# New PSUM banks for the fourth query head, a moved up product, and a new order of work on every engine

### What does this kernel compute?

```python
x = x + tanh(g_xattn) * xattn(layernorm(x), ctx, mask, rms_scale, q_w, kv_w, out_w)
x = x + tanh(g_ffn) * ffn(layernorm(x), router_w, lora_down, lora_up)

def xattn(x, mem, mask, rms_scale, q_w, kv_w, out_w):
    xn, mn = rmsnorm(x, rms_scale), rmsnorm(mem, rms_scale)
    q, k, v = project(xn, q_w), *project(mn, kv_w)
    q, k = rope(q, S + pos) * HEAD_DIM ** -0.5, rope(k, pos)
    p = softmax(where(mask, q @ k.T, MASK_FILL))
    return (p @ v) @ out_w

def ffn(x, router_w, down, up):
    gates = softmax(top2(x[:, 0, :] @ router_w.T))   # one row of gates for each batch
    return x + einsum("bler,ehr,be->blh", einsum("blh,erh->bler", x, down), up, gates)
```

### Which lines change?

1. Fourth query head of each chunk: its projection goes to bank ob, and in TensorE's list it stands ahead of `q_read(n + 3)`. The second and fourth up products of a chunk go to qb instead of ob.
2. The fourth up product of a chunk stands after the next chunk's first transposes; VectorE's last two additions of a chunk (`final`) go with it.
3. Router: its two small products use the banks of the transposes, tp0 and tp1, instead of ob. In the last chunk it stands earlier.
4. Loop order: ScalarE and VectorE take the next chunk's first softmax ahead of its second query; many others move by a place or two.
5. Opening: the loads, the projections and the low parts are ordered anew. The low parts of `wq[1]`'s second half, `wdn`, `wup` and `wo` go from VectorE to GpSimd, and ScalarE scales `wo` in place before it copies it. 20 warming transposes after the first query are gone. `out_down` is done in two halves between the first heads, in bank db. The low half of the first context goes in part to VectorE.

The diff, cut to its core (sync, GpSimd, ScalarE, VectorE, TensorE in this order):

```diff
         def q_bank(n):
-            return ob if n in (1, 3) else qb
+
+            return ob if n % NH == 3 or (n % 2 == 1 and n < 8) else qb
 
         def keys_next(c):
 
             return c % 2 == 0 and c + 2 < N
 
         def up_bank(c, t):
-            return (tp[0], tp[1], enc, db)[t] if c == N - 1 else (db, ob)[t % 2]
+            if c == N - 1:
+                return (tp[0], tp[1], enc, db)[t]
+            if c == N - 2 and t >= 2:
+                return (ob, lg[:, 0:512])[t - 2]
+            return (db, qb)[t % 2]
...
             load_dims(0)
+            load_token_half(0, 0)
             load(raw_kv, kv_w, "kv_in")
+            load(raw_q[:, 1], q_w[:, 1], "q_in1")
...
+            def wq_second_low():
+                for k in range(KC):
+                    pool.wait_ge(s["wq_hi"], 4 + k + 1)
+                    pool.tensor_tensor(wq[1][:, k, GK:2 * GK], raw_q[:, 1, k, :], wq[0][:, k, GK:2 * GK].bitcast(F32),
+                                       ALU.subtract).then_inc(s["wq_ok"], 1)
+
+            def down_up_low():
+                pool.wait_ge(s["wdn_hi"], 1)
+                pool.tensor_tensor(wdn[1][:, :, :], wd32[:, :, :], wdn[0][:, :, :].bitcast(F32), ALU.subtract)\
+                    .then_inc(s["wdn_ok"], 1)
+                pool.wait_ge(s["wup_hi"], 1)
+                pool.tensor_tensor(wup[1][:, :], raw_up, wup[0][:, :].bitcast(F32), ALU.subtract).then_inc(s["wup_ok"], 1)
+
+            def out_low(heads):
+                for h in heads:
+                    pool.wait_ge(s["wo_hi"], h + 1)
+                    pool.tensor_tensor(wo[1][:, h, :], raw_o[:, h, :], wo[0][:, h, :].bitcast(F32), ALU.subtract)\
+                        .then_inc(s["wo_ok"], 1)
...
-                ctx_low(0, True)
+                ctx_low(0, True, (0,))
+                q_sine(0)
                 ctx_scale(0)
-                query(0)
+                q_sum(0)
                 ln1_scale(0, 0)
+                wq_second_low()
                 ln1_scale(0, 1)
                 query(1)
                 normalize(0)
+                query(2)
                 x_low(1, 1, (0, 1))
                 normalize(1)
-                query(2)
-                x_low(1, 1, (2,))
                 query(3)
-                x_low(1, 1, (3,))
+                x_low(1, 1, (2, 3))
                 normalize(2)
+                down_up_low()
                 query(4)
                 normalize(3)
...
+                out_low(range(NH))
                 query(7)
                 for c in range(1, N):
                     i, n = 4 * c, 4 * (c + 1)
                     last, odd = c == N - 1, c % 2 == 1
-                    if not last:
-                        x_low(c + 1, (c + 1) % 2, (0, 1))
                     normalize(i + 1)
                     if not last:
-                        x_low(c + 1, (c + 1) % 2, (2, 3))
+                        x_low(c + 1, (c + 1) % 2, range(KC))
 
                     ln2_scale(c - 1, 0)
                     normalize(i + 2)
@@ -488,8 +521,10 @@
                     if not last:
                         query(n)
 
+                    if last:
+                        router_rank(c // 2)
                     normalize(i + 3)
-                    if odd:
+                    if odd and not last:
                         router_rank(c // 2)
                     if not last:
                         ln1_scale(c + 1, 0)
...
-            def out_high():
+            def out_high(heads):
                 act.wait_ge(s["wo_in"], 16)
-                for h in range(NH):
-                    copy(wo[0][:, h, :], raw_o[:, h, :], "wo_hi", t12[:, 0:1])
+                for h in heads:
+                    copy(raw_o[:, h, :], raw_o[:, h, :], "wo_scaled", t12[:, 0:1])
+                for h in heads:
+                    act.wait_ge(s["wo_scaled"], h + 1)
+                    copy(wo[0][:, h, :], raw_o[:, h, :], "wo_hi")
...
                 swap_halves(0)
+                wq_high(1)
                 q_high(0)
-                v_high(0, v[0][0])
+                x_high(1, 1, (0, 1))
                 k_high(0, kT[0][0][:, :])
                 swap_halves(1)
+                v_high(0, v[0][0])
+                q_high(1)
+                exps(0)
+                swap_halves(2)
                 gates()
-                exps(0)
-                q_high(1)
-                wq_high(1)
-                x_high(1, 1, (0, 1))
                 exps(1)
                 tp_high(0)
-                x_high(1, 1, (2, 3))
-                swap_halves(2)
-                e_high(0, "pv_full", 1)
-                tp_high(1)
                 q_high(2)
                 swap_halves(3)
-                down_up_high()
+                x_high(1, 1, (2, 3))
                 exps(2)
                 q_high(3)
+                tp_high(1)
+                e_high(0, "pv_full", 1)
+                down_up_high()
+                exps(3)
                 e_high(1, "pv_full", 2)
                 swap_halves(4)
-                exps(3)
+                out_down_high()
                 tp_high(2)
                 q_high(4)
+                e_high(2, "pv_full", 3)
                 swap_halves(5)
-                e_high(2, "pv_full", 3)
-                out_high()
                 exps(4)
                 tp_high(3)
+                ctx_high(1, False)
                 q_high(5)
-                ctx_high(1, False)
                 swap_halves(6)
+                e_high(3, "pv_full", 4)
+                out_high((0, 1))
                 v_high(1, v[1][0])
-                e_high(3, "pv_full", 4)
                 q_high(6)
                 swap_halves(7)
-                k_high(1, kT[1][0][:, :])
-                out_down_high()
+                out_high((2, 3))
                 for c in range(1, N):
                     i, n, u = 4 * c, 4 * (c + 1), c // 2 + 1
                     last, odd = c == N - 1, c % 2 == 1
                     tp_high(i)
+                    if c == 1:
+                        k_high(1, kT[1][0][:, :])
+                    else:
+                        q_high(i + 2)
+                    exps(i + 1)
                     q_high(i + 3)
                     if not last:
                         x_high(c + 1, (c + 1) % 2, range(KC))
-                    exps(i + 1)
-                    e_high(i, "pv_full", i + 1)
                     if not odd:
                         d_high(c - 1)
+                    e_high(i, "pv_full", i + 1)
...
+                    if last:
+                        y_high(c // 2)
                     tp_high(i + 2)
                     if not last:
                         q_high(n)
-                    if odd:
+                    if odd and not last:
                         y_high(c // 2)
                     exps(i + 3)
                     if not last:
@@ -731,26 +778,26 @@
                     affine(c - 1, 0)
                     if odd:
                         router_exp(c // 2)
+                    if last:
+                        d_high(c - 1)
                     e_high(i + 2, "pv_full", i + 3)
                     affine(c - 1, 1)
 
                     tp_high(i + 3)
-                    if odd:
+                    if odd and not last:
                         d_high(c - 1)
                     if keys_next(c):
                         v_high(u, v[u % 2][0])
-                    if not last:
-                        q_high(n + 1)
-                        exps(n)
                     if keys_next(c):
                         k_high(u, kT[u % 2][0][:, :])
                     if not last:
+                        exps(n)
                         swap_halves(n + 2)
+                        q_high(n + 1)
+                    e_high(i + 3, "pv_full", i + 4)
                     affine(c - 1, 2)
                     affine(c - 1, 3)
-                    e_high(i + 3, "pv_full", i + 4)
                     if not last:
-                        q_high(n + 2)
                         swap_halves(n + 3)
...
-                k_low(1, kT[1][1][:, :], kT[1][0][:, :])
-                out_down_low()
+                v_low(1, v[1][1], v[1][0])
                 router_weights()
                 for c in range(1, N):
                     i, n, u = 4 * c, 4 * (c + 1), c // 2 + 1
                     last, odd = c == N - 1, c % 2 == 1
+                    if c > 1:
+                        final(c - 2, 2)
                     tp_low(i)
+                    if c > 1:
+                        final(c - 2, 3)
+                    minima(i + 1)
+                    if c == 1:
+                        k_low(1, kT[1][1][:, :], kT[1][0][:, :])
+                    else:
+                        q_low(i + 2)
+                    inverses(i + 1)
                     q_low(i + 3)
-                    minima(i + 1)
-                    inverses(i + 1)
-                    e_low(i)
                     if not odd:
                         d_low(c - 1)
+                    e_low(i)
                     residual(c - 1, 0)
```

(189 more changed lines are left out.)

140 lines of the change are left out of this document (65 added, 75 removed).

### What did one profiled run look like?

How to read it: one execution, slowest core, us unless ns; L and a number is a source line. 1 busy time by engine, 2 the same in 40 slices (tenths; PEclk the granted TensorE clock), 3 DMA queues, 4 the chain that set the end, 5 groups by cost and what they waited for, 6 DMA issues and landing times.

```text
span 503.5 us, 6796 instructions
## 1 busy us (share of the span) xinstructions
PE 431.9 (86%) x2177; PEld 357.0 (71%) x2177; DVE 307.7 (61%) x806; ACT 241.6 (48%) x569; POOL 245.2 (49%) x391
## 2 busy tenths in 40 slices
PE   7869957999869996899779996899689995996794
PEld 6757746988658884688558884788568884875583
DVE  3975885357565767557654777566654755464434
ACT  3467762426264555635354555635454545334102
POOL 2947766245465546545365646545365445322101
PEclk9988987899979999999979999999979997998798
DMA  7950305020013320420014310420022001100102
GB/s 256 373 231 2 107 0 169 0 85 0 2 42 128 109 83 0 167 85 2 0 55 137 104 65 1 168 83 1 1 83 86 1 0 42 44 0 2 75 8 90
DMA packets 11595, 36.32 MB, mean 72 GB/s; under 512 B 2336, under 2 KB 2336, under 8 KB 11424
## 3 DMA queue, kind: packets, MB, share of 16 engines
q1 hardware_dynamic: 11552, 35.81, 19.9%
HBM read 27.42 MB, written 8.39 MB: 71 GB/s over the span
## 4 chain that ended last, share of the span: by engine, by line
PE 54%; DVE 15%; POOL 12%; ACT 11%; issue 6%; DMA 0%; DVEq 0%; POOLq 0%; SPq 0%; ACTq 0%
PE ob L1249 11%; PE db L1249 10%; PE qb L1289 10%; PE lg L1249 6%; PE enc L1392 5%; ACT probs L651 5%; PE qb L1249 4%; ACT q_swap L539 3%; POOL q_swap L394 3%; POOL q_rot L400 3%; PE tp L1259 3%; POOL probs L447 2%; DVE probs L1027 2%; DVE st L867 2%; DVE pT_l L812 2%
## 5 line engine op out<-in xcount | busy, mean ns | idle before, releaser
L447 POOL TENSOR_SCALAR probs<-probs,lrec 128x256 f32<-128x256 f32 x128 | 61.2, 496 | 57.7 <-DVE lrec L1033 57.7
L651 ACT ACTIVATE probs<-probs,lmin 128x256 f32<-128x256 f32 x128 | 63.5, 497 | 34.2 <-DVE lmin L1027 34.1
L1289 PE MATMUL qb<-xT_h,wq_h 128*128 128x512 f32 x120 | 53.1, 442 | 25.8 <-DVE q_rot L912 24.3
L539 ACT ACTIVATE pT_h<-tp 128x512 fp32r<-128x512 f32 x64 | 34.6, 592 | 53.1 <-PE tp L1259 52.7
L1027 DVE CUSTOM_DVE_ANT_0 probs<-lg,bias,rs 128x256 f32<-128x256 f32 x128 | 54.3, 481 | 8.7 <-PE lg L1249 8.5
L345 POOL TENSOR_TENSOR xT_l<-xraw,xT_h 128x512 fp32r<-128x512 f32 x30 | 40.3, 1364 | 31.5 <-ACT xT_h L539 31.5
L812 DVE TENSOR_TENSOR eT_l<-enc,eT_h 128x512 fp32r<-128x512 f32 x32 | 22.1, 691 | 49.8 <-ACT eT_h L539 49.7
L394 POOL TENSOR_TENSOR q_swap<-q_swap,qtab 128x512 f32<-128x512 f32 x32 | 41.3, 1291 | 22.1 <-ACT q_swap L539 22.1
L362 POOL TENSOR_SCALAR ln2s<-mv 128x2 f32<-128x2 f32 x16 | 3.1, 191 | 98.9 <-DVE mv L932 98.9
L1289 PE MATMUL qb<-xT_l,wq_h 128*128 128x512 f32 x120 | 51.2, 427 | 0.0
L1289 PE MATMUL qb<-xT_h,wq_l 128*128 128x512 f32 x120 | 51.1, 426 | 0.0
(11 more groups left out here) (214 smaller groups left out, 1144.5 us busy)
## 6 DMA issues: line engine op xcount, KB each, us to landing
xraw<-in_x_dim_dram SPq DMA_DIRECT2D x16, 512.0 KB, 4.8
x<-in_x_tok_dram SPq DMA_DIRECT2D x16, 512.0 KB, 5.4
out_dram<-x SPq DMA_DIRECT2D x14, 512.0 KB, 2.6
xraw<-in_ctx_dim_dram SPq DMA_DIRECT2D x3, 512.0 KB, 3.8
xraw<-in_ctx_tok_dram SPq DMA_DIRECT2D x3, 512.0 KB, 4.6
probs<-in_q_w_dram SPq DMA_DIRECT2D x2, 512.0 KB, 8.5
ktab<-in_k_table_dram SPq DMA_DIRECT2D x4, 256.0 KB, 4.9
qtab<-in_q_table_dram SPq DMA_DIRECT2D x2, 512.0 KB, 10.6
```

What stands on the lines that cost most here:

```text
L447: pool.tensor_scalar(p, p, lrec[:, i % 2, qt:qt + 1], 1.0, ALU.mult, ALU.mult)\
L539: act.activation(dst, src, ACT.Copy, scale=scale).then_inc(s[done], 1)
L651: act.activation(p, p, ACT.Exp, bias=lmin[:, i % 2, qt:qt + 1], scale=-1.0, accum_out=lsum[:, i % 2, qt:qt + 1]).then_inc(s["ex_done"], 1)
L1289: last = pe.matmul(q_bank(n)[:, :], wq[p][:, k, h * HD:(h + 1) * HD], xT[home][q][:, k, :], start=(k == 0 and j == 0), stop=(k == KC - 1 a ...
```

### How fast was the old version?

| | before |
|---|---|
| time, median of 3 runs | 505.15 us |
| profiled execution, time | 505.22 us |
| its span | 503.5 us |
| TensorE matmuls busy | 431.9 us (86%), 2177 instructions |
| VectorE busy | 307.7 us (61%) |
| GpSimd busy | 245.2 us (49%) |
| ScalarE busy | 241.6 us (48%) |
| mean granted TensorE clock | 0.937 |
| chain that ended last | PE 54%, DVE 15%, POOL 12%, ACT 11%, issue 6% |

### Faster or slower?

Change in run time: -13.2%.

The changed kernel takes 437.88 us (median of 4 runs, 436.59 to 442.59) against 505.31 us for the kernel before in the same comparison: ratio 0.868, with a 95% interval of 0.860 to 0.875. The forecast was 470 us in a range of 455 to 492, so the kernel is 17 us faster than the range allowed, and the gain is 67.4 us where 35 were forecast.

The account below looks back on a forecast made before the run. The prediction took TensorE as the limit in the loop, busy for 86% of the span and otherwise waiting for a bank. Gains of 38 - 10 + 6 + 1 = 35 us gave 470 us, between 455 and 492.

Parts of the forecast that it names:

- the opening: Before the loop: 32 matmuls (6.57 us) fill gaps between first heads, VectorE loses low parts to GpSimd; gain 6 us.
- the end: The end of the kernel: a gain of 1 to 2 us, counted as 1 in the sum.
- With its own bank the projection waits for nothing of the sort; that takes away 38 us.: Loop, fourth query head's projection: its wait for VectorE's read of the third goes; 24.3 + 6 x 2.3 = 38 us.
- The first softmax, ahead of the second query, should be ready.: Loop, ScalarE and VectorE: next chunk's first softmax is ready when TensorE finishes the projection; no size of its own.
- Part of what is freed comes back; I give back 10 us.: Loop: waits for last additions (8.8 us) shrink, but waits on the softmax's chains return; 10 us taken off the gain.
- The low clock.: Loop, after the stall: the projection's twelve matmuls take 5.03 us instead of 2.77; 2.3 us in each of six chunks.
- The way to 516 us.: Slower case: TensorE waits longer for GpSimd and transposes' banks, 5 us in each of seven chunks; slower had chance 0.07.

Follow-up runs that it names:

- statistics earlier: The kernel before with one move alone: VectorE's statistics of the next chunk (ln1) stand two places earlier each; 497.59 us, ratio 0.985.

### Why was the prediction wrong?

**Where the forecast missed.** It gave the loop 28 us, the opening 6 and the end 1. Measured were 43.2, 15.1 and 10.4 us.

**The main cause.** ScalarE and VectorE work through their lists in order, and in each chunk several splits of queries wait there for GpSimd's rotation. Behind them stood the reads and additions that free TensorE's banks. The change takes such work out from behind the splits. The first three of six moves (own bank, order, statistics) did little for that: together they gave 10.8 us, and TensorE's waits for the additions that free db (the bank of the experts' products) rose from 8.8 to 22.4 us while those for the reads of qb (the bank of the queries) fell from 24.3 to 1.8. On a kernel that had the fourth head's own bank, the first softmax ahead of the second query's split, earlier statistics, the router's new banks and the moved up product with what goes with it (475.5 us), moving the third query's split alone behind the additions took the time to 451.0 us. That is the largest single step of all, though it was measured as the last of six: the remaining wait of TensorE for these additions went from 16.5 to 0.6 us. All six moves together, with the old opening, bring the six loop chunks from 335.1 to 286.9 us; the new opening alone gives 13.9 us. ScalarE's wait with a query's split for the rotation also fell, before:

```profile
ACT qT_h L539 <- POOL q_rot L400: 57.6, 23, 5.0
```

and after:

```profile
ACT qT_h L577 <- POOL q_rot L432: 23.2, 18, 4.5
```

This total by itself does not rank the kernels: with the bank undone in the kernel after it is 18.2 us, and that kernel is 9.8 us slower. What counts is what stands behind the wait.

The Trainium skill, in "PSUM — Partial Sum Buffer", section "Engine vs sequencer instructions", says that the queues of ScalarE, VectorE and GpSimd are strictly first in, first out. The traces agree: with the third query's split ahead, ScalarE stood 3.06 us before it and began the next read 0.65 us after the split's start, at 197.64 us, though TensorE had filled that bank by 193.3 us.

**"With its own bank the projection waits for nothing of the sort; that takes away 38 us."** The first half is right; that this takes the time away is the step that failed. With the bank alone the kernel took 503.8 us (ratio 0.994 to 1.001). The row named VectorE's read of the third query as what ended the wait, and the prediction took TensorE's order for the cause. But in the first loop chunk the read came as late as before, and the second up product, which needs the same bank, waited for it 3.87 us, and the next one 2.32 us for db. The size was off as well, for the wait is not alike in the six chunks: it is 5.95 us in three, 5.22 in one and 0.60 in chunks 2 and 4, where the clock stayed at 1.00:

```profile
198.17 0.47 PE L1289 MATMUL qb<-xT_h,wq_h 128*128 128x512 f32 x1 [0.60 <-DVE q_rot L912]
254.48 0.76 PE L1289 MATMUL qb<-xT_h,wq_h 128*128 128x512 f32 x1 [5.95 <-DVE q_rot L912]
```

Why the read was late was in the chain of waits of the kernel before, which the prediction did not follow back; here it is, from the statistics over GpSimd's rotation, the second query's split and the softmax to the read, which ends 0.14 us before the projection starts at 142.50:

```profile
131.42 1.19 DVE st L867 x2
...
133.85 1.30 POOL q_swap L394
...
135.22 1.29 POOL q_rot L400
...
136.53 0.64 ACT qT_h L539
...
138.33 1.24 ACT probs L651 x5
...
140.43 0.59 ACT q_swap L539
...
141.66 0.70 DVE q_rot L912
```

The bank is not worthless. Undone in the kernel after, it costs 9.8 us, and TensorE's waits for these reads go from 1.2 to 8.7 us: with the reads early TensorE comes to them earlier too, and the spare bank covers the rest.

**"The first softmax, ahead of the second query, should be ready."** Right in direction: this order alone gives 9.0 us (496.95 us). Undone in the kernel after it costs 2.7 us by the medians, whose executions overlap, and 4.9 us in the traced six chunks. The prediction named it beside the bank and gave it no term of its own.

**"Part of what is freed comes back; I give back 10 us."** This step failed too, and it is the larger part of the loop's miss. With the whole change nothing came back; it was the single moves that lost part of their gain to the next wait. The 38 us came out as about 33 in the kernel after: 23.1 us of the waits for the third query's read, and 10.2 us of slow matmuls. The other 10 us of the loop's 43.2 came on top, where the prediction took 10 off. Chunks 2 and 4 show it: their wait was 0.60 us and their clock 1.00 before, and each still went from 55.8 to 50.2 us. The idle time of TensorE in the six chunks fell from 36.2 to 5.3 us, so the smaller waits went as well. The third query's split, the largest single step, was not named at all: the list of TensorE's waits did not show its gain, since it showed only once the larger waits ahead were gone.

**The low clock.** That the matmuls behind the stall are slow was seen rightly, and 2.3 us was the right price in the chunk shown. But only the four long stalls had it: there the twelve matmuls took 5.03, 5.34, 5.47 and 5.46 us instead of 2.77, which is 10.2 us, where the prediction counted 6 x 2.3 = 13.8. Over the six chunks nearly the same work was busy 12.3 us less.

**The opening: 6 us forecast, 15.1 measured, 13.9 when tried alone.** The term was mis-sized because it counted little beyond one block of 32 matmuls. That block, with the wait of 3.2 us ahead of it, went from 9.8 to 3.9 us, which are the 6 us. From 60 us to the loop TensorE was busy 23.96 of 33.7 us before, at a granted clock of 0.80, and 15.56 of 18.6 us after, at 1.00:

```profile
60.00:93.70 33.70, 23.96 (x124) 21.46 (x123) 20.17 (x45) 15.22 (x33) 17.95 (x24) 0.80 0.19 63
60.00:78.60 18.60, 15.56 (x96) 13.17 (x96) 13.40 (x35) 13.91 (x31) 16.88 (x22) 1.00 0.17 57
```

Its wait for the second context's low part, made on GpSimd, fell from 5.9 to 1.3 us, and one for a query's low part at about 33 us from 3.4 to 1.4. Which of the opening's moves did that wasn't tried.

**The end: 1 us forecast, 10.4 measured.** The router's banks and the moved up product, with the smaller moves that go with them, brought the stretch after the sixth chunk from 75.2 to 66.7 us. About 2 us of that fall, and of the 10.4 us, are matmuls that now lie ahead of the border. In that stretch TensorE's wait of 1.56 us for the router's low part and one of 2.77 us for an addition that frees db are gone. Earlier places for the router and for the additions were seen in the diff and not priced.

**The way to 516 us.** It supposed that TensorE would wait longer for GpSimd and for the transposes' banks. GpSimd's busy time rose by 9.9 us, and TensorE's largest wait for it fell from 5.9 to 1.3 us. The Trainium skill, in "Trainium Architecture — The Big Picture", section "The five engines, in one table", gives GpSimd as two times slower than VectorE at streaming elementwise work. The trace before agrees roughly: 1283 ns for GpSimd's sum of 128x512 float32, 700 ns for VectorE's subtraction of the same size. Little of that price reached TensorE: its waits for GpSimd in the kernel after are 1.7 us in all.

**What stays open.** The six chunks take 291.9 us in the kernel after and 286.9 in the old kernel with the six moves. So the other moves in the loop are worth nothing there, or cost a little; which of them was not tried. The router's banks and the moved up product were not run apart. The third query's split was moved alone only on the kernel that had the old opening and the five other moves; it was not put back in the kernel after.

### What carries over to other kernels?

When TensorE waits for a read of its bank, follow the reader's own list back before giving TensorE another bank: a read that stands behind a wait for a third engine stays as late as it was, and the next user of the bank pays (0.2% for the bank alone, against 13% for the whole). In lists that run in order, put what frees a bank ahead of what waits for a slow engine. And price such moves as a set: single ones gave 2, 9 and 8 us, those three together 11, and the last of six gave 24.5. Before multiplying one stall by the number of its repeats, look at each of them: here four of six were long.

### What did the runs show of the hardware that was not expected?

How long one stall of TensorE was did not tell what it cost in clock. After 5.95 us of idle time the matmuls stood 0.43 us apart instead of 0.23 for about 4 us (granted clock 0.59 from 142 to 148 us). After two stalls of 3.87 and 2.32 us with three matmuls between them, in the kernel with the bank alone, the clock in the same window was 0.58. In that same kernel the three matmuls right behind the stall of 3.87 us still stood 0.31 and 0.23 us apart, and those behind one of 3.85 us two chunks later 0.57 and 0.43. A stall of 3.3 us (statistics earlier, 140.45 to 143.74 us) left it at 1.00 from 136 to 154 us, yet one of 2.7 us (order alone, 136.03 to 138.75 us) went with 0.79 from 136 to 142 us, and its fourth to tenth matmuls stood 0.43 us apart. What else decides was not tried. In the kernel after, with no stall above 1.6 us in the six chunks, the clock was 1.00 over all of them.
